# First attention of a vision transformer on eight cores: scores in 32-row tiles, context and sums in 32-column tiles

## The chip, the cores and the metric

The kernel runs on all eight cores of one Trainium2 chip. Each core computes two of the sixteen images and none talks to another. The metric is the device time in microseconds (us) of the slowest core. All arithmetic is in 32-bit floats.

## What is computed

Two images of 64 patches each become, with a class token, 65 tokens of 192 features per image; a core therefore works on `T` = 130 columns. Then come a first attention (the stage of this change), four transformer layers (two with a mixture of experts), a second attention and a last expert layer. The reference of the first attention, cut to what matters, is:

```python
# taylor_exp: phi(x) = [1, x/sqrt(sqrt(d)), (x outer x)/(sqrt(2)*sqrt(d))],  d = 16
q = taylor_exp(heads(x @ Wq.T)); k = taylor_exp(heads(x @ Wk.T)); v = heads(x @ Wv.T)   # 12 heads of 16
k_state = sum(k) + cumsum(k)
z = 1 / sum(q * k_state)
A = q @ k.T
y = (A * causal + A) @ v * z
h = h + y @ Wo.T
```

Since phi(q)·phi(k) = 1 + s + s²/2 with s = q·k/4, which is ((s+1)² + 1)/2, the kernel never forms the expanded features: it squares (s+1), adds 1, and multiplies with a mask of 1 and 0.5. The common factor drops out in the division by the row sums.

## The kernel before

The program is written by hand for each engine: a queue of instructions per engine, in the order of the code, and semaphores between them. No scheduler moves anything, so an instruction that waits holds up all that stands behind it on its engine. `h` lies as `hT`, features on the partitions and tokens in columns. Heads are padded from 16 to 32 rows (`HP` = 32), so four heads (`HG` = 4) fill 128 partitions and the twelve make three groups (`NG` = 3).

The first attention runs like this on the kernel before. TensorE makes keys, queries and values (`keys_and_queries`, `values`). VectorE multiplies keys and queries by the reciprocal standard deviation of the tokens (`k3`, L932, and `q3`, L935). Then the queries are copied into a block-diagonal tile `qz`, four blocks of 65 columns per group, with zeros elsewhere: three copies on VectorE (L940), one on ScalarE (L682). So a matmul over 128 rows with 260 moving columns gives the scores of four heads at once, six such matmuls in all (semaphore `a_s`). ScalarE squares each result (L695), VectorE adds 1 and masks it (L949), and 24 matmuls with 17 moving columns (16 value columns and a column of ones) give the context and the sums, tokens on the partitions. VectorE inverts the sums and multiplies (L953, L954), TensorE transposes the context (L1398, L1399), ScalarE and VectorE take it out of PSUM (L698, L957), and `back` multiplies it with the output matrix `a_o` in two chunks and two halves. VectorE adds the two results to `hT` (L960), and TensorE takes the mean of the next layer norm (`ln_mean(1)`).

`mm` is a helper, so nearly every matmul stands under L1237 in the profile. A 32-bit matmul appears there as two records. `keep_warm(n, b)` issues n matmuls of 128 x 128 whose result nobody reads, in places where TensorE would stand idle.

Weights come through `ring`, 20 slots of 128 x 1152 floats, filled by DMAs that the SyncE queue issues in the order of the list `LOADS`; from the 21st entry on each waits until the last user of its slot is done (`last_use`). One entry can take several DMAs (`PARTS`, `sources`); TensorE waits for all of them (`loaded`). All these DMAs run through the same queue.

## Time and profile before

| | |
|---|---|
| median of 3 runs | 293.51 us (292.76 to 294.22) |
| the profiled execution, its own time | 295.71 us |
| span of its slowest core (core 4) | 294.1 us |
| spans of all cores | 288.5 to 294.1 us |
| TensorE busy | 273.0 us, 93% of the span |
| VectorE, ScalarE, GpSimdE busy | 119.0, 112.9, 71.3 us |
| the stretch of the first attention | 20.7 to 32.5 us |

The span runs from the first to the last instruction of a core; 1.6 us of the execution's own time lie outside it. PE is TensorE's matmuls, PEld its weight loads, DVE VectorE, ACT ScalarE, POOL GpSimdE, and SPq the issue of DMAs from the SyncE queue. In a row of the timeline the first number is the start in us from the span's start, the second the length from the first start to the last end, and `x` counts records. A matmul's record lasts until its result is in PSUM, so records overlap.

### The profile page before, as it was taken

To read this page: it belongs to the slowest core of one execution; us is meant where nothing else is said; L and a number is where in the kernel's file an instruction comes from. 1 tells how busy PE (TensorE), PEld (TensorE's weight loads), DVE (VectorE), ACT (ScalarE), POOL (GpSimd) and SP (SyncE) were. 2 spreads that over 40 slices of the span, in tenths; PEclk is the share of its full clock that TensorE was granted. 3 is DMA by queue.
4 is the path that set the end of the run, shared out by engine and by line. 5 is a ranking of instruction groups with operands and counts; after the bars stand their busy time and mean duration, and the time that the engine had idled before them with its cause. 6 is when DMAs were issued, how large, how long until landed. Compare 5 with 4: busy or idle time off the path is not lost.

```text
span 294.1 us, 6998 instructions; the slowest of 8 cores (288.5 to 294.1 us)
## 1 busy us (share of the span) xinstructions
PE 273.0 (93%) x2454; PEld 237.2 (81%) x2454; DVE 119.0 (40%) x326; ACT 112.9 (38%) x367; POOL 71.3 (24%) x91
## 2 busy tenths in 40 slices
PE   7899998999798999999799989899998979999894
PEld 7788985988498999988498849899998846788774
DVE  2336267336734212214843583421221375442431
ACT  2234137322833232402742283323240448861340
POOL 8201125021501322201512150032224015520000
PEclk9999998999989999999999998999999999999969
DMA  6999999996307398784508640536700000000000
GB/s 152 262 276 213 269 247 288 367 299 224 130 1 244 86 217 287 194 289 168 211 6 264 213 167 10 155 73 151 217 3 2 0 0 2 1 3 0 2 0 16
DMA packets 29137, 41.98 MB, mean 143 GB/s; under 512 B 13520, under 2 KB 21392, under 8 KB 29104
## 3 DMA queue, kind: packets, MB, share of 16 engines
q1 hardware_dynamic: 28960, 41.34, 47.3%
q8 instruction: 21, 0.34, 0.5%
q10 hardware_dynamic: 144, 0.20, 0.2%
q14 instruction: 12, 0.10, 0.1%
HBM read 41.43 MB, written 0.10 MB: 141 GB/s over the span
## 4 chain that ended last, share of the span: by engine, by line
PE 76%; DVE 9%; issue 5%; ACT 4%; DMA 2%; POOL 1%; SPq 0%; DVEq 0%; ACTq 0%; POOLq 0%
PE bank L1237 73%; DMA ring<-in_weights 2%; DVE kz L1043 2%; ACT big L727 2%; DVE big L992 1%; PE bank L1440 1%; PE bank L1675 1%; POOL big L575 1%; DVE sm L1008 1%; DVE big L1050 1%; ACT big L815 1%; DVE v L1067 1%; DVE mx L999 1%; ACT big L722 1%; DVE mx L1163 0%
## 5 line engine op out<-in xcount | busy, mean ns | idle before, releaser
L1237 PE MATMUL bank<-big,ring 128*128 128x130 f32 (+1 forms) x640 | 68.4, 287 | 1.5 <-ACT big L848 0.8
L1237 PEld LDWEIGHTS bank<-big,ring 128*128 128x128 f32 (+1 forms) x640 | 62.0, 175 | 6.5 <-issue 5.1
L1237 PE MATMUL bank<-xn,ring 128*128 128x130 f32 (+1 forms) x384 | 35.2, 278 | 0.0
L1237 PEld LDWEIGHTS bank<-xn,ring 128*128 128x128 f32 (+1 forms) x384 | 33.4, 189 | 1.0
L600 POOL TENSOR_TENSOR big<-big 128x390 f32<-128x390 f32 x16 | 17.6, 1116 | 62.2 <-ACT big L788 31.8
L1237 PE MATMUL bank<-big,v 128*128 128x130 f32 (+1 forms) x168 | 28.5, 312 | 1.4 <-DVE big L1050 1.3
L1117 DVE TENSOR_TENSOR big<-big 128x390 f32<-128x390 f32 x16 | 12.1, 768 | 42.5 <-ACT big L788 35.7
L1237 PE MATMUL bank<-ug,ring 128*128 128x130 f32 (+1 forms) x288 | 28.7, 282 | 0.5 <-DVE ug L985 0.5
L788 ACT ACTIVATE big<-bank 128x390 f32<-128x390 f32 x32 | 13.7, 502 | 36.5 <-PE bank L1237 36.5
L1237 PEld LDWEIGHTS bank<-ug,ring 128*128 128x128 f32 (+1 forms) x288 | 25.7, 189 | 2.5 <-issue 1.5
L1237 PEld LDWEIGHTS bank<-big,v 128*128 128x128 f32 (+1 forms) x168 | 23.3, 196 | 2.9 <-issue 2.1
L553 POOL TENSOR_SCALAR ug_next<-uT,vec 128x130 f32<-128x130 f32 x14 | 8.4, 616 | 45.6 <-DVE ug L985 40.0
L1237 PE MATMUL bank<-mean_of 128*128 128x128 f32 x118 | 17.6, 298 | 1.6 <-DVE mean_half L865 1.6
L1237 PE MATMUL bank<-ring,ug 128*65 128x384 f32 (+1 forms) x64 | 17.6, 494 | 0.0
L1237 PEld LDWEIGHTS bank<-mean_of 128*128 128x128 f32 x118 | 15.9, 210 | 2.1 <-issue 2.1
L614 POOL TENSOR_TENSOR big<-big,sm 65x522 f32<-65x522 f32 x11 | 11.6, 1055 | 22.9 <-DVE sm L1174 22.9
L727 ACT ACTIVATE big<-big,mx 65x65 f32<-65x65 f32 x48 | 16.0, 335 | 2.0 <-DVE mx L999 2.0
L705 ACT ACTIVATE sq<-uT 128x130 f32<-128x130 f32 x16 | 4.8, 311 | 27.2 <-DVE uT L975 26.8
L1237 PEld LDWEIGHTS bank<-kz,qT 128*65 128x65 f32 x108 | 12.1, 137 | 3.9 <-issue 3.1
L1440 PEld LDWEIGHTS bank<-cst,big 65*65 65x65 f32 x96 | 8.9, 161 | 7.8 <-issue 7.8
L575 POOL TENSOR_TENSOR big<-big,sm 65x390 f32<-65x390 f32 x16 | 13.4, 834 | 5.4 <-DVE sm L1009 5.4
L1237 PE MATMUL bank<-kz,qT 128*65 128x130 f32 (+1 forms) x108 | 14.2, 287 | 0.4 <-DVE kz L940 0.2
(198 smaller groups left out, 381.4 us busy)
## 6 DMA issues: line engine op xcount, KB each, us to landing
ring<-in_weights SPq DMA_DIRECT2D x51, 576.0 KB, 5.9
ring<-in_weights SPq DMA_DIRECT2D x19, 384.0 KB, 6.5
ring<-in_weights SPq DMA_DIRECT2D x10, 64.0 KB, 4.6
ring<-in_weights SPq DMA_DIRECT2D x4, 128.0 KB, 4.5
ring<-in_weights SPq DMA_DIRECT2D x1, 480.0 KB, 6.7
ring<-in_weights SPq DMA_DIRECT2D x1, 292.0 KB, 2.9
ring<-in_weights SPq DMA_DIRECT2D x6, 48.0 KB, 3.5
ring<-in_weights SPq DMA_DIRECT2D x3, 96.0 KB, 2.8
```

What stands on the lines that cost most here:

```text
L553: pool.tensor_scalar(ug_next[:, c, :], uT[:, c, :], vecs(gain, 2 * layer + c), None, ALU.mult).then_inc(n_next.sem, 1)
L575: return pool.tensor_tensor(p, p, x[:, i, h * HB:(h + 1) * HB].unsqueeze(2).broadcast_to([N, HB, N]), op)
L600: pool.tensor_tensor(x, x, over(cwb[:, e, :], FH), ALU.mult).then_inc(e_mulp.sem, 1)
L614: pool.tensor_tensor(p, p, x, ALU.mult).then_inc(b_nrm, 1)
L705: act.activation(sq[:, c, :], uT[:, c, :], ACT.Square).then_inc(n_sq.sem, 1)
L722: act.activation(P[:, h, i, :], P[:, h, i, :], ACT.Exp).then_inc(p_exp.sem, 1)
L727: last = act.activation(p, p, ACT.Exp, bias=mx[:, i, k:k + 1], accum_out=sm[:, i, k:k + 1])
L788: act.activation(hid[:, slot(e), s * FH:(s + 1) * FH, :], chunks(bank[:, (0, 4)[e % 2] + s], FH), ACT.Gelu).then_inc(e_act.sem, 1)
L1043: last = dve.tensor_tensor(kz[r, h * FH:(h + 1) * FH, :, s * N:(s + 1) * N], src[r], x, ALU.mult)
L1117: dve.tensor_tensor(x, x, over(cwb[:, e, :], FH), ALU.mult).then_inc(e_muld.sem, 1)
L1237: return pe.matmul(dst, lhs, rhs, start=start, stop=stop)
L1440: last = pe.transpose(bank[0:N, u, k * N:(k + 1) * N], P[:, h, i, k * N:(k + 1) * N], ident[0:N, 0:N])
```

## The change

The block-diagonal tile, its zeros and copies go. Each head's scores are a matmul of its own in a tile of 32 rows: the four heads of a group lie in the four row tiles of the array and write to four banks. The six squares and six masks become two each, one per image, of 780 elements per partition. The context is computed the other way round: the values, padded to 32 columns, are stationary in four column tiles and the masked scores move, 65 columns per head, so the result lies features on partitions and needs no transpose. The sums are matmuls of a 32-column block of ones with 195 moving columns, four per image, so they land on the same partitions as the context. ScalarE inverts them by Ln and Exp (`power_of`), VectorE multiplies. The output matrix is loaded in the padded layout, in three chunks, with 24 DMAs (5 before), and behind `v0` in the list. `back` runs once over both images, in three chunks.

```diff
-LOADS = ["tok", "a_qv", "a_k", "a_o"]
+LOADS = ["tok", "a_qv", "a_k"]
 for _l in range(LAYERS):
-    LOADS += [f"{_m}{_l}" for _m in ("q", "k", "v", "o", "oc", "wi", "wf")]
+    LOADS += [f"{_m}{_l}" for _m in ("q", "k", "v")] + ["a_o"] * (_l == 0) + [f"{_m}{_l}" for _m in ("o", "oc", "wi", "wf")]
...
+A_O_PARTS = 5 * HG + HG
...
+                    first = w[:, 0:D].rearrange("(g r) c -> r g c", g=2)
+                    parts = []
+                    for x in range(HG):
+                        r, dst = slice(x * DH, (x + 1) * DH), slot[x * HP:x * HP + DH, 0:NG * 2 * D0]
+                        by_group = dst.rearrange("p (g c) -> p g c", g=NG)
+                        parts += [(by_group[:, 0:2, 0:D0], first[r, :, 0:D0]),
+                                  *((by_group[:, 0:2, D0 + k * D1:D0 + (k + 1) * D1], first[r, :, D0:D]) for k in range(2)),
+                                  (by_group[:, 2, 0:D0], w[r, D:D + D0]), (two(by_group[:, 2, D0:]), twice(w[r, D:2 * D])),
+                                  (slot[x * HP + DH:(x + 1) * HP, 0:NG * 2 * D0], nothing[0:DH, 0:NG * 2 * D0])]
...
-            act.wait_ge(a_qr, 1)
-            own_blocks(0, 1, q3, a_qa)
-            act.wait_ge(c_v, 2)
-            for u, (i, g) in enumerate(GROUPS):
-                act.wait_ge(a_s, u + 1)
-                act.activation(aP[0:N, i, g, :], bank[0:N, (3 + u) % 8, 0:HG * N], ACT.Square,
+            for i in range(IMAGES):
+                act.wait_ge(a_s, i + 1)
+                act.activation(aP[:, i].rearrange("p g (x q) -> p x g q", x=HG),
+                               bank[0:N, A_SCORES[i]:A_SCORES[i] + HG, 0:NG * N].rearrange("p x (g q) -> p x g q", g=NG), ACT.Square,
                                scale=DH ** -0.5, bias=ones[0:N, 0:1]).then_inc(a_sqr, 1)
-            act.wait_ge(a_yt, 1)
-            act.activation(ayT[:, 0, :], bank[:, 3, 0:T], ACT.Copy).then_inc(a_y0, 1)
+            for i in range(IMAGES):
+                act.wait_ge(a_z, i + 1)
+                power_of(aR[:, i, :], bank[:, A_SUMS[i], 0:NG * N], -1.0, 0.0, 1.0, a_r)
...
-            keep_warm(4, 7)
-            pe.wait_ge(a_qa, 1)
-            pe.wait_ge(a_qd, HG - 1)
+            pe.wait_ge(a_qr, 1)
             pe.wait_ge(a_kd, 1)
...
+            for i in range(IMAGES):
+                if i:
+
+                    pe.wait_ge(a_vd, 1)
+                for g in range(NG):
+                    for x in range(HG):
+                        r = slice(x * HP, (x + 1) * HP)
+                        last = mm(bank[0:N, A_SCORES[i] + x, g * N:(g + 1) * N], k3[r, g, i * N:(i + 1) * N],
+                                  q3[r, g * T + i * N:g * T + (i + 1) * N], True, True)
+                last.then_inc(a_s, 1)
+            pe.wait_ge(a_sqr, 1)
             keep_warm(4, 7)
             for i in range(IMAGES):
...
+                pe.wait_ge(a_p, i + 1)
+                for x in range(HG):
+                    last = mm(bank[x * HP:(x + 1) * HP, A_SUMS[i], 0:NG * N], ones[0:N, 0:HP], aP[:, i, :, x * N:(x + 1) * N], True, True)
+                last.then_inc(a_z, 1)
+                for g in range(NG):
+                    for x in range(HG):
+                        last = mm(bank[x * HP:(x + 1) * HP, A_Y[i], g * N:(g + 1) * N], vz[0:N, i, g * HG + x, :],
+                                  aP[:, i, g, x * N:(x + 1) * N], True, True)
+                last.then_inc(a_y, 1)
+                keep_warm(3 - i, (7, 3)[i])
             w = loaded(pe, "a_o")
-            keep_warm(3, 7)
-            pe.wait_ge(a_y0, 1)
-            pe.wait_ge(a_y1, 1)
-            back("a", 5, w, ayT, 2)
-            keep_warm(3, 7)
+            keep_warm(4, 3)
+            pe.wait_ge(a_yd, IMAGES)
+            back("a", 0, w, ayT, NG)
+            keep_warm(3, 3)
```

On TensorE, between the values and the output projection, the program before had these rows (`big` holds the masked scores and the context, `kz` the block-diagonal queries, `qT` the keys; each row is a matmul as issued, its output's size and their number).

```order
L1237 MATMUL bank<-ring,uT 65x192 x4
L1237 MATMUL bank<-mean_of 128x128 x4
L1237 MATMUL bank<-kz,qT 65x260 x6
L1237 MATMUL bank<-v,big 65x17 x24
L1237 MATMUL bank<-mean_of 128x128 x4
L1398 MATMUL bank<-cst,big 128x65
L1399 MATMUL bank<-cst,big 128x65
L1398 MATMUL bank<-cst,big 128x65
L1399 MATMUL bank<-cst,big 128x65
L1237 MATMUL bank<-mean_of 128x128 x3
L1237 MATMUL bank<-big,ring 128x130 x4
```

In the same place the changed program has these rows (`big` now also holds the queries).

```order
L1226 MATMUL bank<-ring,uT 65x192 x4
L1226 MATMUL bank<-big,qT 65x65 x24
L1226 MATMUL bank<-mean_of 128x128 x4
L1226 MATMUL bank<-big,ones 32x195 x4
L1226 MATMUL bank<-big,v 32x65 x12
L1226 MATMUL bank<-mean_of 128x128 x3
L1226 MATMUL bank<-big,ones 32x195 x4
L1226 MATMUL bank<-big,v 32x65 x12
L1226 MATMUL bank<-mean_of 128x128 x6
L1226 MATMUL bank<-big,ring 128x130 x6
```

The six wide score matmuls have become 24 small ones, the 24 context matmuls stand in two halves behind sums of their own, and six `keep_warm` matmuls stand without a break ahead of the projection, which has six matmuls instead of four.

On the SyncE queue the program before issued, from the third part of `a_qv` on:

```order
L489 DMA ring<-in_weights 64x192 x2
L489 DMA ring<-in_weights 128x768
L489 DMA ring<-in_weights 128x128
L489 DMA ring<-in_weights 128x2x64
L489 DMA ring<-in_weights 64x128
L489 DMA ring<-in_weights 64x2x64
L489 DMA ring<-in_weights 64x256
L489 DMA ring<-in_weights 128x1152 x3
L489 DMA ring<-in_weights 128x6x128
```

The changed program issues this; the six rows from the first of 16 partitions on stand four times, and `o0` (128x6x128) follows them.

```order
L495 DMA ring<-in_weights 64x192 x2
L495 DMA ring<-in_weights 128x768
L495 DMA ring<-in_weights 128x1152 x3
L495 DMA ring<-in_weights 16x2x128
L495 DMA ring<-in_weights 16x2x64 x2
L495 DMA ring<-in_weights 16x128
L495 DMA ring<-in_weights 16x2x64
L495 DMA ring<-in_weights 16x768
```

The matrices of layer 0 (`q0`, `k0`, `v0`) have moved ahead of `a_o`, and `o0` and all behind it now stand behind 19 more DMAs.

## Rows read from the trace of the kernel before

**Rows 1.** The page: busy time by engine, and the closing chain by engine.
```profile
PE 273.0 (93%) x2454; PEld 237.2 (81%) x2454; DVE 119.0 (40%) x326; ACT 112.9 (38%) x367; POOL 71.3 (24%) x91
PE 76%; DVE 9%; issue 5%; ACT 4%; DMA 2%; POOL 1%; SPq 0%; DVEq 0%; ACTq 0%; POOLq 0%
```

**Rows 2.** Spans and mean granted TensorE clock (1 is 2.4 GHz).
```profile
core 3: 288.5 us, clock 0.993
core 4: 294.1 us, clock 0.971
```

**Rows 3.** Timeline of core 4, first attention: start, length, engine, line, operation.
```profile
20.66 1.49 PE L1237 MATMUL bank<-ring,uT 128*65 128x192 f32 x8
21.24 0.55 DVE L935 TENSOR_TENSOR big<-bank,ln_rstd 128x390 f32<-128x390 f32 x1
21.90 1.13 DVE L940 COPY kz<-big 32x390 f32<-32x390 f32 x3
23.06 0.55 DVE L943 COPY v<-bank 65x384 f32<-65x384 f32 x1
...
23.28 2.82 PE L1237 MATMUL bank<-kz,qT 128*65 128x260 f32 x12 [0.24 <-DVE kz L940]
24.00 2.67 ACT L695 ACTIVATE big<-bank,ones 65x260 f32<-65x260 f32 x6 [1.58 <-PE bank L1237]
24.59 1.73 DVE L949 SCALAR_TENSOR_TENSOR big<-big,cst 65x260 f32<-65x260 f32 x4 [0.97 <-ACT big L695]
...
25.93 2.96 PE L1237 MATMUL bank<-v,big 128*65 128x17 f32 x48
...
30.77 1.13 PE L1237 MATMUL bank<-big,ring 128*128 128x130 f32 x8
...
32.01 0.29 DVE L960 TENSOR_TENSOR hT<-hT,bank 128x130 f32<-128x130 f32 x1 [0.15 <-PE bank L1237]
...
32.45 0.46 PE L1237 MATMUL bank<-hT,mean_of 128*128 128x130 f32 x2
...
32.97 1.28 PE L1237 MATMUL bank<-mean_of 128*128 128x128 f32 x10
```

**Rows 4.** Groups by form, core 4: count, busy us, mean ns, idle before.
```profile
L727 ACT ACTIVATE big<-big,mx 65x65 f32<-65x65 f32 x48 | 16.0, 335 | 2.0 <-DVE mx L999 2.0
...
L695 ACT ACTIVATE big<-bank,ones 65x260 f32<-65x260 f32 x6 | 2.7, 474 | 1.6 <-PE bank L1237 1.6
...
L949 DVE SCALAR_TENSOR_TENSOR big<-big,cst 65x260 f32<-65x260 f32 x6 | 2.5, 423 | 1.4 <-ACT big L695 1.4
...
L960 DVE TENSOR_TENSOR hT<-hT,bank 128x130 f32<-128x130 f32 x2 | 0.6, 292 | 1.2 <-PE bank L1237 1.2
```

**Rows 5.** Timeline of core 4: Ln and Exp behind each other; a DVE operation of 260 columns.
```profile
19.21 0.37 ACT L625 ACTIVATE ln_rstd<-bank,eps 128x130 f32<-128x130 f32 x1 [1.30 <-PE bank L1237]
19.68 0.31 ACT L627 ACTIVATE ln_rstd<-ln_rstd 128x130 f32<-128x130 f32 x1
20.09 0.43 DVE L919 TENSOR_TENSOR uT<-xc,ln_rstd 128x260 f32<-128x260 f32 x1 [2.58 <-ACT ln_rstd L627]
```

**Rows 6.** Timeline of core 3 near its end: matmuls in tiles of 32 rows.
```profile
277.93 1.36 PE L1237 MATMUL bank<-cwT,sel 32*128 32x130 f32 x24 [0.18 <-DVE cwT L1223]
```

**Rows 7.** Timeline of the SyncE queue: single DMA issues.
```profile
6.61 0.66 SPq L489 DMA_DIRECT2D ring<-in_weights  x1
...
10.35 0.58 SPq L489 DMA_DIRECT2D ring<-in_weights  x1
...
194.42 0.38 SPq L489 DMA_DIRECT2D ring<-in_weights  x1
...
206.35 1.33 SPq L489 DMA_DIRECT2D ring<-in_weights  x1
```

**Rows 8.** The page: DMA issues, KB each, median us to landing.
```profile
ring<-in_weights SPq DMA_DIRECT2D x6, 48.0 KB, 3.5
```

**Rows 9.** A window of core 1; the third number from the end is the clock.
```profile
28.50:32.50 4.00, 4.00 (x27) 4.00 (x27) 0.88 (x3) 0.28 (x1) 0.00 (x0) 0.57 0.82 172
```

More of the change, by code:

```diff
@@ L82 @@
 LOADS += ["b_sc", "b_k", "b_q", "b_o", "shared"] + [f"pair{_p}" for _p in range(E // 2)]
-PARTS = {"a_qv": 3, "a_o": 5, "b_sc": 3, "b_o": 3, "shared": 8, **{f"pair{_p}": 3 for _p in range(E // 2)}}
+A_O_PARTS = 5 * HG + HG
+PARTS = {"a_qv": 3, "a_o": A_O_PARTS, "b_sc": 3, "b_o": 3, "shared": 8, **{f"pair{_p}": 3 for _p in range(E // 2)}}
 OUTS = {name: k for k, name in enumerate(["a", *(f"{_m}{_l}" for _l in range(LAYERS) for _m in "of"), "b", "r"])}
@@ L227, in vit_tower @@
         cut[0] = 0
-        aP = part(128, IMAGES, NG, HG * N)
-        rden = part(N, IMAGES, HEADS)
-        ay = part(N, IMAGES, HEADS, DH)
-        ayT = part(128, 2, T)
+        aP = part(N, IMAGES, NG, HG * N)
+        aR = part(128, IMAGES, NG * N)
+        ayT = part(128, NG, T)
         q3 = part(128, NG * T)
@@ L453, in sources @@
                 if name == "a_o":
-                    return [(slot[:, 0:D0], w[:, 0:D0]), (two(slot[:, D0:2 * D0]), twice(w[:, 0:D])),
-                            (slot[D1:128, 2 * D0:3 * D0], w[D1:128, D:D + D0]),
-                            (two(slot[D1:128, 3 * D0:4 * D0]), twice(w[D1:128, D:2 * D])),
-                            (slot[0:D1, 2 * D0:4 * D0], nothing[0:D1, 0:2 * D0])]
+                    first = w[:, 0:D].rearrange("(g r) c -> r g c", g=2)
[7 more added lines that the diff above has]
+                                  (slot[x * HP + DH:(x + 1) * HP, 0:NG * 2 * D0], nothing[0:DH, 0:NG * 2 * D0])]
+                    return parts
                 if name == "b_o":
@@ L794, in _ @@
             t5_norm(LAYERS, 0)
-            act.wait_ge(c_mem, 7)
+            act.wait_ge(c_mem, 6)
             for g in range(NG):
@@ L936, in _ @@
                               ALU.mult).then_inc(a_qr, 1)
[L937 to L941 removed]
             dve.wait_ge(a_v, 1)
+            dve.wait_ge(c_mem, 3)
             dve.tensor_copy(vp[:, :, :, 0:DH], bank[0:N, 2, 0:IMAGES * D].rearrange("p (i h d) -> p i h d", i=IMAGES, h=HEADS)
                             ).then_inc(a_vd, 1)
[L945 to L949 removed]
+            for i in range(IMAGES):
+                dve.wait_ge(a_sqr, i + 1)
+                p = aP[:, i].rearrange("p g (x q) -> p (g x) q", x=HG)
+                dve.scalar_tensor_tensor(p, p, 1.0, over(causal, HEADS), ALU.add, ALU.mult).then_inc(a_p, 1)
             for i in range(IMAGES):
                 dve.wait_ge(a_y, i + 1)
[L952 to L957 removed]
+                dve.wait_ge(a_r, i + 1)
+                dve.tensor_tensor(ayT[:, :, i * N:(i + 1) * N], bank[:, A_Y[i], 0:NG * N].rearrange("p (g q) -> p g q", g=NG),
+                                  aR[:, i, :].rearrange("p (g q) -> p g q", g=NG), ALU.mult).then_inc(a_yd, 1)
             for c in range(2):
                 wait(dve, (y_0, y_1)[c], OUTS["a"], 1)
[L960 removed]
+                dve.tensor_tensor(hT[:, c, :], hT[:, c, :], bank[:, c, 0:T], ALU.add).then_inc(a_res, 1)
             dve.wait_ge(a_res, 2)
@@ L1377, in _ @@
             values(2, w[:, 2 * HEADS * HP:]).then_inc(a_v, 1)
-            keep_warm(4, 7)
-            pe.wait_ge(a_qa, 1)
-            pe.wait_ge(a_qd, HG - 1)
+            pe.wait_ge(a_qr, 1)
             pe.wait_ge(a_kd, 1)
-            for u, (i, g) in enumerate(GROUPS):
-                mm(bank[0:N, (3 + u) % 8, 0:HG * N], k3[:, g, i * N:(i + 1) * N], qz[:, g, i, :], True, True).then_inc(a_s, 1)
-            pe.wait_ge(a_vd, 1)
-            for u, (i, g) in enumerate(GROUPS):
-                pe.wait_ge(a_p, u + 1)
-                for x in range(HG):
-                    h = g * HG + x
-                    last = mm(bank[0:N, 1 + i, h * (DH + 1):(h + 1) * (DH + 1)], aP[:, i, g, x * N:(x + 1) * N],
-                              vz[:, i, h, 0:DH + 1], True, True)
-                if g == NG - 1:
-                    last.then_inc(a_y, 1)
+            for i in range(IMAGES):
+                if i:
[6 more added lines that the diff above has]
+                last.then_inc(a_s, 1)
@@ L1394, in _ @@
+            pe.wait_ge(a_sqr, 1)
             keep_warm(4, 7)
             for i in range(IMAGES):
-                pe.wait_ge(a_yd, i + 1)
-                y = ay[:, i].rearrange("p h d -> p (h d)")
-                pe.transpose(bank[:, 3, i * N:(i + 1) * N], y[:, 0:D0], ident[0:N, 0:N])
-                last = pe.transpose(bank[:, 4, i * N:(i + 1) * N], y[:, D1:D], ident[0:N, 0:N])
-            last.then_inc(a_yt, 1)
-            w = loaded(pe, "a_o")
-            keep_warm(3, 7)
-            pe.wait_ge(a_y0, 1)
```

44 lines of the change are left out of this document (10 added, 34 removed).

## The prediction

> **What bounds the kernel now.** I read the page first: TensorE is busy 93% of the span and holds 76% of the chain that ended last [rows 1]. So time taken out of TensorE's queue, or out of a wait that stops it, counts, and nothing else does. Then the cores: core 4 needs 294.1 us at a mean clock of 0.971, core 3 288.5 us at 0.993 [rows 2]. The metric is the slowest core, and its distance is mostly clock. The sum below is made on core 4's span of 294.1 us; that execution took 295.71 us and the median is 293.51, so I carry the difference found over to the median.
>
> The timeline of the first attention shows a pipeline [rows 3]. The queries `q3` are ready at 21.24 + 0.55 = 21.79. Three copies on VectorE fill until 23.03, and TensorE starts the scores at 23.28, so 1.24 us go to the block-diagonal tile and 0.25 us is VectorE's hand-over to TensorE. The scores take 2.82 us, the squares run from 24.00 to 26.67 behind them, the masks behind those, and 48 context records follow from 25.93 to 28.89. Warm matmuls, the division, transposes and evictions lead to the projection at 30.77; its second half is added at 32.01, and the mean of the next norm starts at 32.45. What the change is worth is how far 32.45 moves.
>
> **The change, step by step.** *Start of the scores.* The copies and the warm matmuls ahead of the scores go. The values end their issue at about 21.8 (20.66, 1.49 long, the last record's own tail included) [rows 3], so the scores start at 21.79 + 0.25 = 22.04, 1.24 us earlier.
>
> *Small tiles on TensorE.* No row shows a tile of 65 x 65 in 32 rows, or 32 columns wide. A full-height record of 128 columns follows the next one every (1.28 - 0.28)/9 = 0.111 us [rows 3]. Bounds for a record of 65 columns: above, no overlap, 2.96/48 = 0.062 us, the spacing of the 17-column records with a 65-column weight tile; below, four tiles at once, 0.111 x 65/128/4 = 0.014. The nearest row is 24 records of 130 columns in tiles of 32 rows: (1.36 - 0.28)/24 = 0.045 us each [rows 6], 0.41 of the full-height spacing. I take 0.045 for the scores and the context, since a shorter record need not be issued faster, and 0.111 x 195/128 x 0.41 = 0.069 for the sums (bounds 0.042 and 0.169).
>
> The Trainium skill, "TensorEngine Tiling (Array Packing)", section Theoretical Speedup, gives up to 4x for a dimension of 32 or less. By that the 130-column row would stand at 0.028, and it stands at 0.045, 2.4x; with the full factor the projection would start 2.3 us earlier than in my sum.
>
> *First image through the element-wise engines.* Scores of image 0: 24 x 0.045 = 1.08, first at 22.04, the last result at 23.30. ScalarE starts 0.12 later (as 23.88 to 24.00 before), at 23.42. The square of 780 elements: 260 take 0.474 and 65 take 0.335 [rows 4], so 0.71 ns an element, 0.474 + 520 x 0.00071 = 0.85 us; the upper bound is three of the old, 1.42. It ends at 24.27. VectorE starts at 24.39. Its mask of 780: 260 took 0.423 [rows 4], and between 130 (0.292) [rows 4] and 260 (0.43) [rows 5] an element costs 1.06 ns, so 0.423 + 0.55 = 0.975; upper bound 1.27. It ends at 25.37, and TensorE goes on at 25.61. The second image's scores, squares and masks run behind this, one square later (mask done at 26.46), before TensorE asks for them. They also wait for the copy of the values out of bank 2 (`a_vd`): with the queries' copies gone it runs from 22.3 to 22.8 and is hidden behind the first image's scores. GpSimdE's two memsets that go were hidden, and nothing is gained by them.
>
> *TensorE's queue from 25.61.* Sums 8 x 0.069 = 0.55, context 24 x 0.045 = 1.08, three warm matmuls 6 x 0.111 = 0.67, sums 0.55, context 1.08, six warm matmuls 12 x 0.111 = 1.33: together 5.26, so the projection can start at 30.87. Beside it the other chain: the second sums are complete at about 28.7, Ln and Exp take 0.12 + 0.52 + 0.36 = 1.00 (from 0.37 and 0.31, starts 0.47 apart [rows 5], plus 65 columns each), VectorE's product 0.12 + 0.36, hand-over 0.24, which gives 30.42. That is hidden by the warm matmuls. So the queue itself decides: 30.87 against 30.77 before, 0.10 us later. What was won at the scores (1.24) is spent on sums, wider context records and nine warm matmuls in sequence.
>
> *The projection.* Twelve records instead of eight: 4 x 0.111 = 0.44 us until the second half. All behind it is unchanged. Sum: 0.10 + 0.44 = 0.54 us slower, 293.5 + 0.5 = 294.0 us. With all TensorE tiles at the lower bound the element-wise chain decides (28.56) and the gain is 2.21 - 0.44 = 1.8; at the upper bound the loss is 3.3. The upper bounds of square and mask add 0.57 + 0.30 = 0.87.
>
> *The loads.* 19 more DMA issues stand in the SyncE queue. The five parts of `a_o` went out 3.74/5 = 0.75 us apart; 23 issues from 194.42 to 206.35 were 0.52 apart, with little traffic [rows 7]. `q0`, `k0` and `v0` now go first (0.63 + 2 x 0.47), so `a_o` starts at about 8.2; 24 issues end between 8.2 + 24 x 0.52 = 20.7 and 8.2 + 24 x 0.75 = 26.2. A 48 KB part lands after 3.5 us [rows 8]: 24.2 to 29.7. TensorE asks for it after the second context and two warm matmuls, at 29.98. So it is hidden, at the slow end by 0.3 us only. The matrices of layer 0 behind it come up to 12 us later: `o0` is issued in the low or middle twenties and is first used after 50 us, so this costs nothing either.
>
> The Trainium skill, "DMA: Bandwidth & Descriptors", section Rules for kernel authors, says that transfers under 64 KB pay mostly overhead, and all 24 parts are 16 to 48 KB. Here 19 more of them cost issue time on a queue that has it to spare, by my sum 10 to 14 us of it; the rule becomes rival 3 if they cost more.
>
> **The rivals.** *1. The small tiles overlap better* (faster). With records at 0.025 us (0.050 for sums) TensorE goes on at 25.13 and the queue is 0.40 + 0.60 + 0.67 + 0.40 + 0.60 + 1.33 = 4.00, projection at 29.13: a gain of 1.64 - 0.44 = 1.2, 292.3 us. For it: each head's tile is independent and writes its own bank. Against it: [rows 6] showed 0.045 with four tiles too, and 65-column records give little to overlap. It turns the sign below about 0.039 us a record.
>
> *2. TensorE's clock falls in this stage* (slower). On core 1 it stood at a mean of 0.57 over 4.0 us from 28.5, that is at its lower level of 1.2 GHz for most of it [rows 9], right behind the context records of 17 columns; core 4 was at 2.4 GHz there. The changed stage puts records of small tiles in the same place, and its queue now decides to the end, so a fall on the slowest core costs 0.43 x 4.0 = 1.7 us: 295.7. Against it: more columns move than before.
>
> *3. `a_o` comes late* (slower). It decides from an issue spacing of 0.76 us; each 0.04 above that costs 1 us, at 0.85 about 2.3: 296.3. For it: 0.75 is what five parts showed under traffic; against it: the traffic ends when `v0` has landed, near 20 us.
>
> *4. The tiles do not overlap at all*, and the change does not do what it says (slower): scores' end 0.40 later, sums 1.35 and contexts 1.48 each, projection at 33.67, 3.3 us more: 296.9.
>
> **How the numbers follow.** Forecast 0.47, rival 1 0.22, rival 2 0.14, rival 3 0.12, rival 4 0.05. The forecast's own range, for square and mask above and a record between 0.035 and 0.05, is 293.1 to 295.0. The range to hold 8 in 10 reaches to rival 1's better half and most of rival 2: 292.0 to 296.0. A measurement of this kernel tells about 0.5%, 1.5 us, from no change. Faster than that needs a spacing below 0.022: 0.15, all from rival 1. Slower takes most of rivals 2 and 3, all of 4 and 0.03 of the forecast: 0.25. Within: 0.60.
>
> **What would show it.** Scores starting at 22.0; one square of 0.85 and one mask of 0.98 us per image; TensorE on the first sums at 25.6; 24 records of context in 1.1 us; the projection starting straight behind the warm matmuls near 30.9, not behind VectorE or a DMA; the next mean at 33.0. Wrong it would be if TensorE waits at the projection for the ring, if the records stand 0.03 or 0.06 apart, or if the clock row between 22 and 33 us falls on the slowest core.

## The result and the profile after

The changed kernel takes 293.21 us (median of 17 runs, 290.63 to 317.82), the kernel before beside it on the same chip 295.46 us (17 runs). The ratio is 0.992 with a 95% interval of 0.9894 to 0.9946: 0.8% faster, 1.6 to 3.1 us. The forecast was 0.5 us slower. The measured time lies in the range that went with it, 292.0 to 296.0 us, but only because the forecast started from runs of the kernel before with a median of 293.51 us, 2 us less than its median here; the sign was missed. Ratios are taken against runs on the same chip; the longest times (317.82 us) are executions in which the cores of a die ran at a lower clock, and no ratio or mean here counts them.

The page, busy time and closing chain (compare [rows 1]):

```profile
PE 268.6 (93%) x2510; PEld 233.3 (80%) x2510; DVE 116.3 (40%) x316; ACT 112.5 (39%) x365; POOL 68.5 (24%) x88
PE 74%; DVE 8%; ACT 6%; issue 6%; DMA 2%; POOL 1%; SPq 0%; DVEq 0%; ACTq 0%; POOLq 0%
```

Spans and clocks of the slowest and the fastest core (compare [rows 2]):

```profile
core 6: 290.1 us, clock 0.981
core 7: 286.7 us, clock 0.994
```

TensorE is still the engine that counts, at the same share of a shorter span. The slowest core lies 3.4 us behind the best one (5.6 before), again by its clock. The timeline of core 6 through the first attention (compare [rows 3]; columns as there, and the stage begins 0.14 us earlier than there, at 20.52 instead of 20.66):

```profile
20.52 1.49 PE L1226 MATMUL bank<-ring,uT 128*65 128x192 f32 x8
21.09 0.56 DVE L931 TENSOR_TENSOR big<-bank,ln_rstd 128x390 f32<-128x390 f32 x1
21.93 0.58 PE L1226 MATMUL bank<-big,qT 32*65 32x65 f32 x24
...
22.64 1.85 ACT L690 ACTIVATE big<-bank,ones 65x780 f32<-65x780 f32 x2 [2.81 <-PE bank L1226]
22.88 0.58 PE L1226 MATMUL bank<-big,qT 32*65 32x65 f32 x24 [0.36 <-DVE v L935]
23.66 1.89 DVE L941 SCALAR_TENSOR_TENSOR big<-big,cst 65x780 f32<-65x780 f32 x2 [0.94 <-ACT big L690]
...
24.78 0.54 PE L1226 MATMUL bank<-big,ones 65*32 65x195 f32 x8
25.11 0.54 PE L1226 MATMUL bank<-big,v 65*32 65x65 f32 x24
...
25.59 0.94 PE L1226 MATMUL bank<-mean_of 128*128 128x128 f32 x6
...
26.45 0.54 PE L1226 MATMUL bank<-big,ones 65*32 65x195 f32 x8
26.81 0.52 PE L1226 MATMUL bank<-big,v 65*32 65x65 f32 x24
...
27.26 1.60 PE L1226 MATMUL bank<-mean_of 128*128 128x128 f32 x12
...
28.01 0.36 DVE L945 TENSOR_TENSOR big<-bank,big 128x195 f32<-128x195 f32 x1 [1.32 <-ACT big L625]
28.70 1.51 PE L1226 MATMUL bank<-big,ring 128*128 128x130 f32 x12
29.64 0.29 DVE L949 TENSOR_TENSOR hT<-hT,bank 128x130 f32<-128x130 f32 x1 [1.27 <-PE bank L1226]
...
30.72 0.29 DVE L949 TENSOR_TENSOR hT<-hT,bank 128x130 f32<-128x130 f32 x1 [0.79 <-PE bank L1226]
31.16 0.46 PE L1226 MATMUL bank<-hT,mean_of 128*128 128x130 f32 x2 [0.28 <-DVE hT L949]
```

What to see: 24 records of small tiles take 0.58 us from first start to last end. One such record of 65 columns lasts 0.22 us here, so in the scores one starts (0.58 - 0.22)/23 = 0.016 us after another, and in the context (0.54 - 0.22)/23 = 0.014. Sums and context of an image take 0.81 us together (24.78 to 25.59); the forecast had 0.55 + 1.08 = 1.63. The projection starts at 28.70, and the mean that stood at 32.45 starts at 31.16. From the mean of the first norm to this one it is 15.08 us on core 7, against 16.22 on core 3 before, two cores whose clock did not fall there: the stage gives 1.14 us.

One gap is new. The last projection result is there at 30.21, and VectorE adds it at 30.72. The chain that ended last, on core 7, in order of time (start, us, what):

```profile
27.98 2.25 PE bank L1226 x20
30.23 0.03 issue
30.25 0.02 DVEq L138
30.27 0.45 issue
30.72 0.30 DVE hT L949
```

VectorE has what it waited for and starts 0.45 us later, with nothing in the profile that it waits for. Before, the same addition followed its result after 0.11 us [rows 3].

**Where the 2.3 us come from.** I call a core undisturbed whose mean clock is at least 0.990, and the time lost to the clock of a core (1 - mean clock) x span. The name means few falls, not none: in the profiles such a core still has one between 141 and 178 us. Undisturbed cores take 287.05 us (median of 40; 288.5 before, the median over all chips). By stretches between fixed matmuls on two of them: the first attention stage -1.14 us, the layers -0.2 behind layer 0 and -0.1 to -0.3 behind layer 2, which I did not trace further, the second attention, which the change does not touch, +0.50 (36.11 to 36.61). (These add up to -1.0 to -1.2; where the rest of the 1.45 lies I did not trace.) The slowest core is 3.0 us faster (mean 293.8 over all chips to 290.8), because it also loses less to the clock (7.8 to 6.0 us). So about half of this comes from work and half from the clock. (The 2.3 us above are against the kernel before on that one chip, whose cores are not on record; on the chip of e0 below it is 3.0 us as well.)

The clock falls in pieces: from 2.4 to 1.2 GHz for some 3.4 us, 1.7 us lost each. They come on both kernels near 50, 79, 146 and 175 us, some of them twice as long. (A further one comes behind a core's last matmul and costs nothing.) The kernel before has in addition a double one near 281 us on some cores. Core 1 before and core 1 after, a window there (the third number from the end is the clock):

```profile
281.50:288.00 6.50, 6.05 (x50) 5.55 (x47) 1.97 (x4) 1.05 (x3) 0.00 (x0) 0.50 0.01 3
```
```profile
278.00:286.00 8.00, 6.15 (x74) 5.37 (x74) 2.76 (x7) 1.73 (x4) 0.00 (x0) 1.00 0.01 2
```

A core that has it beside three of the usual ones loses about 8.5 us. 13% of the cores before lose so much (83 runs over all chips), none of 128 after. With eight cores and the slowest as the metric, these 13% are the slowest core in 57 of the 83 runs. That was not in my forecast at all.

### The profile page after: what moved, and what is told of

It reads as the page before. It is cut to its first block, busy times and chain, and to the rows that moved or that the text cites. A ratio compares the mean times of both kernels' runs of the same rounds, so it can differ in the third digit from the quotient of the medians.

```text
span 290.1 us, 7095 instructions; the slowest of 8 cores (286.7 to 290.1 us)
## 1 busy us (share of the span) xinstructions
PE 268.6 (93%) x2510; PEld 233.3 (80%) x2510; DVE 116.3 (40%) x316; ACT 112.5 (39%) x365; POOL 68.5 (24%) x88
## 4 chain that ended last, share of the span: by engine, by line
PE 74%; DVE 8%; ACT 6%; issue 6%; DMA 2%; POOL 1%; SPq 0%; DVEq 0%; ACTq 0%; POOLq 0%
PE bank L1226 71%; ACT big L724 3%; DVE kz L1032 2%; DMA ring<-in_weights 2%; PE bank L1430 1%; POOL big L573 1%; PE bank L1665 1%; ACT big L812 1%; DVE big L981 1%; ACT big L719 1%; DVE mx L988 1%; DVE mx L1152 1%; DVE big L1039 1%; DVE v L1056 1%; DVE sm L997 0%
## 5 line engine op out<-in xcount | busy, mean ns | idle before, releaser
L1226 PE MATMUL bank<-big,ring 128*128 128x130 f32 (+1 forms) x644 | 67.1, 281 | 2.0 <-ACT big L845 0.8
L1226 PEld LDWEIGHTS bank<-big,ring 128*128 128x128 f32 (+1 forms) x644 | 60.8, 171 | 6.8 <-issue 5.3
L1226 PE MATMUL bank<-big,v 128*128 128x130 f32 (+3 forms) x216 | 29.2, 290 | 1.6 <-DVE big L1039 0.9
L785 ACT ACTIVATE big<-bank 128x390 f32<-128x390 f32 x32 | 13.7, 501 | 36.3 <-PE bank L1226 36.3
L1226 PEld LDWEIGHTS bank<-big,v 128*128 128x128 f32 (+3 forms) x216 | 24.0, 174 | 3.3 <-issue 2.4
L1226 PE MATMUL bank<-mean_of 128*128 128x128 f32 x122 | 18.7, 305 | 1.9 <-DVE mean_half L862 1.6
L1226 PEld LDWEIGHTS bank<-mean_of 128*128 128x128 f32 x122 | 16.7, 215 | 2.7 <-issue 2.5
L1032 DVE TENSOR_TENSOR kz<-bank,rstd 64x390 f32<-64x390 f32 x16 | 9.0, 562 | 12.3 <-PE bank L1226 12.0
L1226 PE MATMUL bank<-big,kz 128*65 128x261 f32 x48 | 12.6, 392 | 1.3 <-ACT big L812 0.9
## 6 DMA issues: line engine op xcount, KB each, us to landing
ring<-in_weights SPq DMA_DIRECT2D x1, 292.0 KB, 2.5
```

The source lines that it names most:

```text
L785: act.activation(hid[:, slot(e), s * FH:(s + 1) * FH, :], chunks(bank[:, (0, 4)[e % 2] + s], FH), ACT.Gelu).then_inc(e_act.sem, 1)
L1032: last = dve.tensor_tensor(kz[r, h * FH:(h + 1) * FH, :, s * N:(s + 1) * N], src[r], x, ALU.mult)
L1226: return pe.matmul(dst, lhs, rhs, start=start, stop=stop)
```

## The experiments

"Falls" below means cores that lose 8 us (7.6 or more), out of all cores of the timed runs. It is a stand-in for the double fall near 281 us, whose place is on record only for the one profiled execution of each kernel, and it is not exact: cores 1 and 3 of e8 have the double fall and lose 6.7 us, while core 6 of e4 and core 3 of e6 lose 8.5 us without it, by a double one near 148. "Second attention" is the time from the mean of the squares of its first norm to the mean of the norm behind it. The rows for before take all chips together, and each ratio is against the kernel before on the run's own chip. e4, e9 and e10 are single executions and stand below only.

| run | second attention, us | falls | undisturbed, us | slowest, mean us | ratio to before (95%) |
|---|---|---|---|---|---|
| before | 36.11 | 13% of 664 | 288.5 | 293.8 | 1 |
| changed | 36.61 | 0 of 128 | 287.05 | 290.8 | 0.992 (0.989 to 0.995) |
| e0 changed, another chip | 36.6 | 0 of 48 | 287.4 | 290.8 | 0.990 (0.986 to 0.994) |
| e1 same tile in a row | 36.6 | 0 of 96 | 288.6 | 292.2 | 0.996 (0.993 to 0.999) |
| e2 clearing later | 36.6 | 0 of 48 | 287.6 | 290.8 | 0.990 (0.987 to 0.994) |
| e3 twelve records more | 36.6 | 0 of 88 | 288.5 | 291.6 | 0.993 (0.990 to 0.995) |
| e5 scores part alone | 36.1 | 11 of 80 | 287.8 | 293.5 | 1.000 (0.996 to 1.003) |
| e6 context of 32 columns | 36.1 | 19 of 88 | 288.5 | 294.7 | 1.002 (0.999 to 1.004) |
| e7 no warm matmuls | 36.6 | 20 of 96, in the stage | none | 292.7 | 0.997 (0.994 to 1.001) |
| e8 ten writes ahead | 36.25 | 10 of 96 | 286.4 | 291.4 | 0.994 (0.991 to 0.998) |
| e11 no warm in between | 36.6 | 0 of 48 | 286.25 | 289.5 | 0.988 (0.984 to 0.992) |
| e12 before, with a delay | 36.45 | 1 of 88 | 288.9 | 293.1 | 0.996 (0.995 to 0.998) |
| e13 e8 with the delay | 36.74 | 0 of 40 | 286.8 | 290.9 | 0.992 (0.989 to 0.994) |
| e14 four writes ahead | 36.30 | 8 of 88 | 287.5 | 292.7 | 0.997 (0.994 to 1.000) |
| e15 best | 36.74 | 0 of 48 | 286.7 | 290.1 | 0.987 (0.985 to 0.990) |

**The changed kernel again, on another chip.**

> The changed kernel itself again, as the yardstick of this chip. The gain of cores whose clock never fell before the last stage is 1.2 us in the two profiles (mean of the next norm at 31.16 instead of 32.35 on such cores, and the same 1.2 us still at the last norm). Theory 1: the rest of the 0.8% is clock, fewer falls to 1.2 GHz on the slowest core; then the undisturbed cores are 1.2 to 1.4 us faster here too, and the time of the slowest core 0.4% to 1.0% lower, as the falls come. Rival: something else in the later stages is faster too; then undisturbed cores differ by 2 us or more.

292.87 us against 295.77. The gain and the gap at 30.72 repeat.

**Order of the tiles.** The records of one tile stand behind one another, instead of going round the four tiles:

```diff
-                for g in range(NG):
-                    for x in range(HG):
+                for x in range(HG):
+                    for g in range(NG):
```

> Only the order of the small matmuls changes: the three groups of one head tile stand behind each other, so neighbours share a tile. Theory A (neighbours in different tiles run at the same time, which is why a record takes 0.015 us): scores and context records then take 0.03 to 0.056 us, each block of 24 grows from 0.55 to 1.0 to 1.5 us, and the projection starts 1.2 to 2.5 us later than the 28.7 of the changed kernel; time 0.4% to 0.8% above it. Rival B (records of a small weight tile are simply issued fast, whatever tile they are in): nothing moves, blocks of 0.55 us and the projection at 28.7.

Core 3, TensorE, start and length of each block:

```profile
22.17 1.94 PE L1226 MATMUL bank<-big,qT 32*65 32x65 f32 x48
...
25.80 0.93 PE L1226 MATMUL bank<-big,v 65*32 65x65 f32 x24
...
30.18 1.51 PE L1226 MATMUL bank<-big,ring 128*128 128x130 f32 x12
```

A block of 24 grows from 0.54 to 0.93 us, (0.93 - 0.22)/23 = 0.031 us from start to start instead of 0.014, and from the first norm's mean to the next it takes 1.3 us more than in the changed kernel: all that the stage gave. Records overlap when neighbours are in different tiles, and much less when not. It shows that the gain of the stage is this overlap.

**Clearing later.** GpSimdE's clearing of `PT` starts at 30.33, between the two additions. It is made to wait for both:

```diff
-                    wait(pool, y_1, OUTS["a"], 1)
+                    pool.wait_ge(a_res, 2)
```

> GpSimdE clears PT only once both halves are added to hT, instead of as soon as the projection is done. In the changed kernel the second addition starts 0.51 us after the projection's last result, 0.39 us after GpSimdE began its clearing of 1.4 us; before, the two started together, 0.11 us after the result. Theory: the clearing holds up VectorE's start; then the addition starts 0.12 us after the result and the next mean at 30.75 instead of 31.16, 0.4 us (0.14%) faster. Rival: the wait has another cause; then the gap of 0.5 us stays and the time is the same.

Core 1:

```profile
28.90 1.51 PE L1226 MATMUL bank<-big,ring 128*128 128x130 f32 x12
...
30.92 0.29 DVE L949 TENSOR_TENSOR hT<-hT,bank 128x130 f32<-128x130 f32 x1 [0.78 <-PE bank L1226]
31.33 1.40 POOL L561 MEMSET big<- 128x1560 f32 x1 [24.23 <-DVE hT L949]
```

The clearing has moved behind the addition and the addition is still 0.51 us behind its result (30.41). GpSimdE is not the cause.

**Everything behind the stage 1.3 us later.**

```diff
-            keep_warm(4, 3)
+            keep_warm(10, 3)
```

> Six more unread 128 x 128 matmuls (12 records, 1.33 us) ahead of the projection, so that everything behind it comes as late as before the change. If the whole gain of the change is the 1.2 us of this stage, the time is that of the kernel before (ratio 1.000, within 0.3%). If part of the gain is that the clock falls less often in or behind this stage because of what TensorE does in it, the undisturbed cores match the kernel before but the slowest core stays 0.3% to 0.5% below it.

Undisturbed cores stand where they stood before (288.5), and yet the ratio is 0.993, with no falls. So the clock part of the gain is not a matter of when the rest of the program runs. e4 is the kernel before again:

> The kernel before once more, for the places at which the clock falls. In its first profile one core of eight fell to 1.2 GHz inside the first attention (28.5 us) and two fell for twice the usual length at 281 us; in the five profiles of the changed kernel and its variants none of 40 cores did either. Theory C (the old first attention makes the clock fall on some cores, and the slowest core is one of them): at least one core falls between 22 and 35 us again, or at 281. Rival: these two places were chance; then no core falls there.

Its cores take 288.7 to 295.1 us. Core 7 (293.2 us) has the double fall from 280.5 and core 1 one at 28.5; the slowest, core 6, has neither, but a double one near 148. So the double fall near 281 does not by itself make the slowest core.

**The scores part alone** (row tiles, two squares and masks; context, transposes and loads as before).

```diff
+                for x in range(HG):
+                    r = slice(x * HP, (x + 1) * HP)
+                    last = mm(bank[0:N, A_SCORES[i] + x, g * N:(g + 1) * N], k3[r, g, i * N:(i + 1) * N],
+                              q3[r, g * T + i * N:g * T + (i + 1) * N], True, True)
...
-            for u, (i, g) in enumerate(GROUPS):
+            for i in range(IMAGES):
```

> Half of the change: scores in tiles of 32 rows, two squares and two masks of 780, no block-diagonal tile; context with 17 moving columns, division, transposes, projection and loads as before. By the traces the masked scores of image 0 are ready near 25.6, the 48 context records take 2.96 us as before, so the projection starts about 0.2 to 0.4 us earlier than the 30.77 of before: the early scores alone bring almost nothing. Theory C (the context of 17 columns brings the clock down): the share of cores that lose more than 6 us stays near the 29% of the kernel before, time 0% to 0.2% below it. Rival D (the falls come from the waits around the block-diagonal copies): the share drops to 10% or less and the time is 0.6% to 0.9% below.

Core 5, TensorE and then VectorE (this core is 0.3 us ahead of [rows 3] when the stage begins):

```profile
24.59 2.98 PE L1232 MATMUL bank<-v,big 128*65 128x17 f32 x48
...
28.60 0.23 PE L1400 MATMUL bank<-cst,big 65*128 65x65 f32 x1
...
29.77 1.13 PE L1232 MATMUL bank<-big,ring 128*128 128x130 f32 x8 [0.23 <-DVE big L952]
```
```profile
29.33 0.29 DVE L952 COPY big<-bank 128x130 f32<-128x130 f32 x1 [0.97 <-PE bank L1400]
```

From mean to mean it takes 0.65 us less than before, in the whole nothing is won, with falls as before. The addition to `hT` is in time here; instead the copy at 29.33 comes 0.5 us behind the last transpose, which ends at 28.83, and TensorE waits for it. I understood that only later.

**Context matmuls of 32 columns** in the kernel before (its context and sums read 32 columns per head instead of 17, the same values).

```diff
-                    last = mm(bank[0:N, 1 + i, h * (DH + 1):(h + 1) * (DH + 1)], aP[:, i, g, x * N:(x + 1) * N],
-                              vz[:, i, h, 0:DH + 1], True, True)
+                    last = mm(bank[0:N, 1 + i, h * HP:(h + 1) * HP], aP[:, i, g, x * N:(x + 1) * N],
+                              vz[:, i, h, :], True, True)
```

> The kernel before, with one edit: the 24 context matmuls move the 32 padded columns of a head instead of 17 (the other 15 are zeros, nobody reads them). A record stays 0.062 us from the next, since 32 columns take less than the weight tile of 65, so a core whose clock never falls takes the same time. Theory C (few moving columns in this stretch bring the clock down): fewer cores lose more than 6 us than the 29% of before, and the slowest core is 0.2% to 0.7% faster. Rival: the time and the share stay, and the clock gain of the change has another source.

The block takes as long as with 17 columns (2.97 us), nothing is won, and falls stay. How many columns move in that block is not what keeps the falls near 281 us away. (Neither e5 nor e6 has a fall between 22 and 35 us in its profile.)

**No warm matmuls in the stage** (13 taken out).

> The changed kernel without its 13 unread matmuls between the scores and the projection (4 after the scores, 3 between the images, 2 and 4 behind them). By the queue: sums of image 0 start when its mask is done, and the second image's when its own mask is done at 25.6 plus 0.24, at 25.8 instead of 26.45; then Ln, Exp and the product give the projection at 28.0 instead of 28.7. Theory C: an idle TensorE lets the clock fall in or behind this stage on some cores, the share above 6 us rises over the 3% to 10% of the changed kernel, and the time is the same or slower although undisturbed cores gain 0.6 us. Rival: the clock does not mind, and the time is 0.2% below that of the changed kernel.

Core 4, its projection, and the clock there:

```profile
27.52 2.94 PE L1226 MATMUL bank<-big,ring 128*128 128x130 f32 x12 [1.18 <-DVE big L945]
```
```profile
27.50:31.50 4.00, 3.98 (x19) 3.85 (x20) 0.58 (x2) 0.00 (x0) 0.92 (x1) 0.57 1.00 284
```

The projection starts 1.0 us earlier (core 4's scores start 0.18 before core 6's above) and takes 1.4 us longer: all eight cores fall to 1.2 GHz inside the stage, five of them twice. The warm matmuls, 26 x 0.111 = 2.9 us of this stage's queue, are what the stage pays for its clock, and as a whole they are worth it: 0.992 with them, 0.997 without, though the two intervals just overlap.

**VectorE's late start.** The idea that is left, theory E below: the late start belongs to a fixed place of VectorE's instruction stream. Count instructions and waits as one place each, behind the product that makes the keys (L929). The second addition is the 19th place of the changed kernel. The 19th of the kernel before is its fifth mask, that of the scores part alone the copy at 29.33 (late by 0.4 us, above). And the fifth mask before is late too; on core 3, ScalarE's squares go 23.90 to 26.57 without a break, so the fifth ends near 26.1, and the mask could start at 26.2:

```profile
24.49 1.73 DVE L949 SCALAR_TENSOR_TENSOR big<-big,cst 65x260 f32<-65x260 f32 x4 [0.97 <-ACT big L695]
26.65 0.76 DVE L949 SCALAR_TENSOR_TENSOR big<-big,cst 65x260 f32<-65x260 f32 x2 [0.43 <-ACT big L695]
```

It was hidden there behind TensorE's queue of context records. The test puts writes ahead of it, in time in which VectorE is idle (ten, then four):

```diff
             dve.memset(mean_half[:, :], 0.5 / D).then_inc(c_mean, 1)
+            for k in range(10):
+                dve.memset(half_y[:, k:k + 1], 0.0)
```

> The changed kernel, and ten one-column writes more on VectorE right after its first two, in time in which it waits for the images. The change left VectorE with ten instructions fewer. Theory E (two late starts of VectorE, 0.45 us before the second addition to hT at 30.72 and 0.5 us near 255.9 in the second attention, stand at fixed places of its instruction stream, and the ten missing instructions moved them there): both move away, the second half of hT is added at 30.3, the mean behind it starts 0.4 us earlier, and the second attention takes 36.1 us again (36.65 in the changed kernel). Rival (they come from the work at those places, such as the bank that the warm matmuls write): both stay, 30.72 and 36.65. For the clock: if the double falls near 281 us hang on where the second attention stands to its tail, they come back (12% of the cores losing 8 us or more, ratio to before rising from 0.990 to about 0.996); if they do not hang on it, no core loses 8 us and the ratio stays at 0.990 or goes to 0.988.

> The changed kernel with four such writes on VectorE instead of ten. Theory E: the 0.45 us late start lies four instructions earlier in the program than in the changed kernel, so ahead of the products or the masks of the first attention or in an idle stretch, and the addition at 30.72 starts near 30.3. Rival: it stays in front of the second addition to hT.

Ten writes ahead bring what was the ninth place there, the second mask; four bring the fifteenth, the second product. Core 2 of e8, then core 3 of e9:

```profile
23.71 0.97 DVE L943 SCALAR_TENSOR_TENSOR big<-big,cst 65x780 f32<-65x780 f32 x1 [0.93 <-ACT big L690]
...
25.06 0.97 DVE L943 SCALAR_TENSOR_TENSOR big<-big,cst 65x780 f32<-65x780 f32 x1 [0.38 <-issue]
...
30.36 0.29 DVE L951 TENSOR_TENSOR hT<-hT,bank 128x130 f32<-128x130 f32 x1 [0.38 <-PE bank L1228]
```
```profile
27.50 0.37 ACT L625 ACTIVATE big<-big 128x195 f32<-128x195 f32 x1
28.39 0.36 DVE L947 TENSOR_TENSOR big<-bank,big 128x195 f32<-128x195 f32 x1 [1.74 <-ACT big L625]
...
28.90 1.58 PE L1228 MATMUL bank<-big,ring 128*128 128x130 f32 x12
```

Both are late, by 0.38 us (the mask before ends at 24.68) and 0.42 us (0.52 behind the Exp, 0.10 in the changed kernel), exactly there, and the addition (30.36) is in time. In e9 TensorE waits for the late product, and the projection comes at 28.90. Five kernels with five different instructions at that place: theory E holds. The same goes for the second place, the last maximum of the second attention. Core 7 of the changed kernel, then core 3 of the kernel before:

```profile
255.67 0.70 DVE L1152 TENSOR_REDUCE mx<-bank 65x2 f32<-65x522 f32 x1 [1.13 <-PE bank L1226]
```
```profile
257.00 0.70 DVE L1163 TENSOR_REDUCE mx<-bank 65x2 f32<-65x522 f32 x1 [0.77 <-PE bank L1237]
```

VectorE stands idle 1.13 us before it in the changed kernel and 0.77 before and in e8; in e9 the lag stands four places earlier, on a reciprocal. What it is inside VectorE no run shows.

**The bank of the warm matmuls.**

```diff
-            keep_warm(3, 3)
+            keep_warm(3, 7)
```

> The changed kernel; the six warm matmuls ahead of the projection write bank 7 instead of bank 3. If the 0.45 us ahead of the second addition to hT comes from the banks around it, the addition starts at 30.3 instead of 30.72. If it comes from VectorE's instruction stream (theory E), nothing moves.

The edit moves the three warm matmuls behind the projection, which run while VectorE adds, and not, as the expectation has it, the six ahead of it; those still write bank 3. On core 7 the last result is at 29.62, the addition at 30.13: still 0.51 us. The bank of these three is out.

But e8 is not faster than the changed kernel. Its undisturbed cores are, by 0.65 us, the best so far; its slowest is 0.6 us slower, since 10 of 96 cores lose 7.6 us or more again, and the double fall is back: in the profile cores 1 and 3 have it. Core 1 (window and clock; the changed kernel's core 1 stands above with 1.00):

```profile
278.00:286.00 8.00, 7.55 (x63) 6.62 (x60) 2.27 (x5) 1.47 (x4) 0.00 (x0) 0.57 0.01 2
```

That was the second half of the theory: the changed kernel is late by 0.4 us in the second attention, and this lateness keeps the double falls away. If so, the lateness must do it when put in by hand, in the kernel before too:

```diff
+                if u == BU - 1:
+                    dve.tensor_tensor(y_scaled[:, :, :], uT[:, :, :], over(ln_rstd[:, :], 2), ALU.mult)
                 m = mx[:, i, 2 * s:2 * s + 2]
```

> The kernel before; VectorE makes one product of 128x260 more (into a tile that nothing reads, 0.43 us) ahead of the last maximum of the second attention, after its wait, which makes the second attention some 0.4 us longer at the place where the changed kernel has VectorE's late start. If the delay keeps the double falls near 281 us away: no core loses 8 us or more (12% before), the cores without any fall take 0.4 to 0.5 us more, and the slowest core of a run is 1 to 1.5 us faster than before (ratio about 0.996). If it does not: 12% stay, ratio 1.0015.

> The changed kernel with the ten writes ahead (0.994 of before, double falls on 10% of the cores) and the same product of 0.43 us in the second attention. If the delay keeps the falls away: no core loses 8 us, cores without a fall take 286.8 instead of 286.4 us, ratio about 0.988. If not: 10% stay and the ratio is 0.995.

> The changed kernel with four writes ahead instead of ten, now timed. Its late start falls on the second product of the first attention and it has none that TensorE waits for in the second, which takes 36.26 us. If the missing delay in the second attention brings the double falls back, 10% of the cores lose 8 us or more here too, ratio 0.994 to 0.996. If the falls belong to something else in the ten writes, none does, and the ratio is 0.989.

In e12 VectorE, on core 1:

```profile
256.73 0.47 DVE L1163 TENSOR_TENSOR y_scaled<-uT,ln_rstd 128x260 f32<-128x260 f32 x1 [0.77 <-PE bank L1239]
257.21 0.70 DVE L1165 TENSOR_REDUCE mx<-bank 65x2 f32<-65x522 f32 x1
```

A kernel made longer on its undisturbed cores (288.5 to 288.9) is 0.4% faster on the metric, and falls go from 13% (25 of 160 cores on its own chip) to 1 core of 88. In e13 they go from 10 of 96 to none, and e14, whose second attention takes 36.30 us, has 8 of 88. Over the table without e7, the five kernels with a second attention of 36.1 to 36.3 us have falls on 9 to 22% of their cores, and those from 36.45 on have 1 core of 632. The double falls themselves, counted in the one profiled execution of every kernel, say the same: those with a second attention of at most 36.3 us (before, e4, e5, e6, e8, e9, e14) have one near 281 us on 10 of 56 cores, the eleven others on none of 88. The second half holds. Of e13 I expected 0.988 and it is 0.992, an interval that overlaps that of e8: the falls are settled by it, a gain over e8 is not.

**The parts together.** First without the three warm matmuls between the images:

```diff
-                keep_warm(3 - i, (7, 3)[i])
+                if i:
+                    keep_warm(2, 3)
```

> The changed kernel without the three warm matmuls between the two images (six records of 0.111 us, 0.67 us in TensorE's queue). If TensorE's queue decides when the second context ends, everything behind it moves 0.6 us earlier: context of image 1 at 26.2, projection at 28.1, and the ratio to before falls from 0.990 to 0.988. If the element-wise chain of image 1 decides (its second mask ends at 25.55), the context cannot come before 25.6 + 0.25 + 0.35 = 26.2 either, so both give nearly the same there; behind it the Ln, Exp and product of image 1 (1.2 us) then decide and the projection starts at 28.1. For the clock: the stretch without records is one in which TensorE's granted clock could fall in the stage on some cores, as on all cores of the run without any warm matmuls; that would cost 1 to 1.7 us on the slowest core.

On core 6 the context of image 1 comes at 26.02 instead of 26.81, the projection at 27.93 (28.1 expected), no core falls in the stage, and the ratio is 0.988. Then with the ten writes and the delay:

> The changed kernel without the three warm matmuls between the images (0.988), with the ten writes ahead (no late start in front of the second addition to hT, 0.4 us) and the product of 0.43 us in the second attention. If the parts add up: cores without a fall at 286.0 us, no double fall near 281 us, ratio about 0.986. If the delay does not keep the falls away: ratio 0.991.

0.987 (0.985 to 0.990), the lowest of all, but not to be told apart from e11. Both are faster than the kernel before. Whether either beats the changed kernel is not shown: e15's interval just touches that of the changed kernel and overlaps e0's.

## Why the prediction was wrong

The forecast's mechanism, a stage in which TensorE's queue decides from 25.61 on and gives back what the scores won, failed in one term of the sum, and a term was missing.

- **The small tiles, mis-sized.** I took 0.045 us a record from [rows 6] and "since a shorter record need not be issued faster". Measured: 0.014 to 0.016 within a block, at the lower bound of 0.014 that I had worked out as 0.111 x 65/128/4. I read the mean of a whole row as the floor for a record when it was not one. The row itself is uneven; core 3 of the kernel before, records of TensorE up to two moments of that row:

```profile
277.92:278.58 0.66, 0.65 (x11) 1.00 0.00 0
277.92:278.94 1.02, 1.01 (x23) 1.00 0.00 0
```

The number behind `x` counts the records that ran in the stretch: twelve of the 24 begin in the 0.36 us between the two, 0.030 us apart, where four tiles at once give 0.111 x 130/128/4 = 0.028. The slow start is what makes the mean 0.045; what causes it I did not trace. So the scores' last result comes at 22.51 instead of 23.30; sums and context 0.81 instead of 1.63 us per image. The sums at 0.041 a record (0.33/8) hit their lower bound of 0.042. The Trainium skill, "TensorEngine Tiling (Array Packing)", section Theoretical Speedup, gives up to 4x for a dimension of 32 or less. By that rule the projection was to start at 28.6, and it started at 28.70; against 0.111 x 65/128 = 0.056 the rows here make it 3.5 to 4. e1 shows that this needs neighbouring records in different tiles.
- **Start of the scores** 22.04, measured 21.93, with the stage 0.14 us earlier on this core. Right.
- **Square and mask** 0.85 and 0.975 us, measured 1.85/2 = 0.92 and 0.97 (a single one, in e8). Right within 0.07; TensorE goes on at 24.78 instead of 25.61, nearly all of it by the scores' end.
- **TensorE's queue** 5.26 us, measured 3.92 (24.78 to 28.70): two times 0.82 less, and 0.3 more at the changes from one shape to the next, of which my sum had none.
- **The projection** +0.44, measured 1.51 - 1.13 = +0.38. Right. The second addition behind it comes 0.4 us later than I had it, for a reason the diff does not show: VectorE's stream is shorter, and a late start that was hidden behind the context records now falls where TensorE waits.
- **The loads.** `a_o` is not waited for: rival 3 did not happen, nor did rival 4. The sizes were misread: sixteen of the 24 parts are 8 KB and four are 16 KB, so not all are "16 to 48 KB"; it changed nothing.
- **Rival 1** happened, with 0.22. It said 0.025 us and a gain of 1.2; the stage gave 1.14, at a smaller spacing and with the late addition taking 0.4 back, so that its number came out is luck in part.
- **Rival 2** went the other way. In twelve profiled runs of the changed kernel and its versions with warm matmuls no core fell between 22 and 35 us (96 cores), while four of 24 did in the kernel before, e4 and e12, and none of 16 in e5 and e6. The double falls near 281 us went too, by the lateness in the second attention. That is the missing term: I priced a fall on the slowest core only where the change was made, and took all clock elsewhere as the same on both sides. By the slowest core's 7.8 and 6.0 us it is worth as much as the stage.

Open: why 0.4 us in the second attention decide over a fall 20 us later; why the second attention takes 36.25 us in e8 and 36.09 to 36.11 before; what in the layers gives the 0.2 to 0.3 us on undisturbed cores; and which part of the change takes away the falls near 28 us, if any does.

## What to carry to other kernels

Price small tiles by their columns and by the four tiles at once, and issue neighbours into different tiles; the mean of a row of wider records is an upper bound, not the value, and the pace inside the row is worth reading first. When the metric is the slowest of eight cores, count what share of the cores has each fall of the clock before and after: a delay of 0.4 us far from the change was worth 0.4% here, with the undisturbed cores slower. And a change in the number of instructions on an engine moves its late starts, so look for gaps that the profile calls issue on both sides before pricing what sits on them.

## What was not expected of the hardware

- VectorE starts some instructions about 0.4 us late (0.38 to 0.45 us), at fixed places of its stream (instructions and waits counted). Ten one-column writes in idle time move them.
- Records of 65 columns in four tiles of 32 rows or 32 columns follow each other every 0.014 to 0.016 us; 24 of them take 0.93 us instead of 0.54 when three matmuls, six records, in a row use the same tile.
- A matmul of 17 and one of 32 moving columns take the same time on the 65-column weight tile (2.96 and 2.97 us for 48 records).
- Without its warm matmuls the stage falls to half clock on all eight cores, and the projection takes 2.94 instead of 1.51 us.
